# First expert layers in the last stage: three split passes or one 32-bit product

**Profile.** How to read it: one execution, slowest core, us unless ns; L and a number is a source line. 1 busy time by engine, 2 the same in 40 slices (tenths; PEclk the granted TensorE clock), 3 DMA queues, 4 the chain that set the end, 5 groups by cost and what they waited for, 6 DMA issues and landing times. The chain is left out here.

```text
span 1896.2 us, 49161 instructions
## 1 busy us (share of the span) xinstructions
PE 1780.6 (94%) x15940; PEld 1328.1 (70%) x15941; DVE 1433.9 (76%) x3546; ACT 1171.5 (62%) x3365; POOL 272.1 (14%) x506
## 2 busy tenths in 40 slices
PE   4989999999779999999999999999999999979997
PEld 2436777777556777777777777777777777767776
DVE  5984777777768888888888888888888888744445
ACT  1114888888527676777676767777677767633441
POOL 2212222121200100101001000010010000001552
PEclk9995999999859999999999999999999999989999
DMA  2007000000220100101001001010010100031224
GB/s 63 1 0 107 2 0 0 0 0 0 61 73 24 46 23 22 45 22 42 25 22 44 22 25 42 22 43 24 22 44 22 39 28 19 20 95 35 76 66 149
DMA packets 78964, 67.10 MB, mean 35 GB/s; under 512 B 15289, under 2 KB 67138, under 8 KB 78914
## 3 DMA queue, kind: packets, MB, share of 16 engines
q1 hardware_dynamic: 74562, 57.42, 10.3%
q0 software_dynamic: 4352, 9.05, 1.4%
HBM read 22.25 MB, written 18.25 MB: 21 GB/s over the span
## 5 line engine op out<-in xcount | busy, mean ns | idle before, releaser
L1331 DVE TENSOR_REDUCE smin<-psum 128x1 f32<-128x768 f32 (+7 forms) x512 | 369.0, 752 | 109.5 <-PE psum L1155 106.5
L1447 ACT ACTIVATE prob_long<-psum,smin 128x1024 f32<-128x1024 f32 (+3 forms) x256 | 243.8, 953 | 140.2 <-DVE smin L1331 140.1
L1171 PE MATMUL psum<-ident,prob_long 128*128 128x128 f32 x1664 | 235.9, 277 | 9.7 <-ACT probT_short L1456 9.3
L659 ACT ACTIVATE prob<-psum,smin 128x128 f32<-128x128 f32 x512 | 183.2, 385 | 89.2 <-DVE smin L608 89.2
L1171 PEld LDWEIGHTS psum<-ident,prob_long 128*128 128x128 f32 x1664 | 184.2, 141 | 37.8 <-issue 32.2
L1189 PE MATMUL psum<-probT_long,v 128*64 128x256 f32 (+1 forms) x1792 | 207.8, 371 | 0.0
L1456 ACT ACTIVATE probT_long<-psum 128x512 f32<-128x512 f32 x256 | 152.4, 595 | 87.7 <-PE psum L1171 85.5
L1340 DVE TENSOR_SCALAR prob_long<-prob_long,recip 128x1024 f32<-128x1024 f32 (+3 forms) x256 | 171.0, 668 | 9.1
L1189 PEld LDWEIGHTS psum<-probT_long,v 128*64 128x64 f32 x1792 | 122.9, 136 | 61.2 <-issue 16.4
L1152 PE MATMUL psum<-kh,qh 64*128 64x512 f32 (+3 forms) x768 | 157.2, 405 | 3.4 <-ACT prob_long L1447 2.1
L1347 DVE COPY probT_long<-psum 128x512 f32<-128x512 f32 (+3 forms) x256 | 124.8, 488 | 36.2 <-PE psum L1171 34.7
(11 more groups left out here) (247 smaller groups left out, 3656.8 us busy)
## 6 DMA issues: line engine op xcount, KB each, us to landing
xsb<-xT SPq DMA_DIRECT2D x33, 512.0 KB, 3.1
ws<-wqk SPq DMA_DIRECT2D x33, 256.0 KB, 2.3
rows_of_slots<-zero SPq DMA_DIRECT2D x9, 528.0 KB, 7.7
xg<-rows_of_slots SPq DMA_DIRECT2D x18, 264.0 KB, 2.6
rows<-rows_of_tokens SPq DMA_DIRECT2D x64, 64.0 KB, 1.8
yg<-results_of_tokens SPq DMA_DIRECT2D x16, 256.0 KB, 4.2
rows_of_tokens<-xn SPq DMA_DIRECT2D x8, 256.0 KB, 2.3
out_x<-x SPq DMA_DIRECT2D x8, 256.0 KB, 2.9
```

The costliest lines, as they stand in the source:

```text
L659: last = nc.scalar.activation(prob[:, h, :], bS[g % 2][:, (h % Q4) * P:(h % Q4 + 1) * P], ACT.Exp, bias=smin[:, h:h + 1], scale=-1.0, accu ...
L1171: last = nc.tensor.transpose(bank[:, (k - first) * P:(k - first + 1) * P], prob[j % 2][:, h, k * P:(k + 1) * P], core.ident[:])
L1331: nc.vector.tensor_reduce(smin[:, j, h:h + 1], logit_bank(j, h)[:, 0:n], AX.X, ALU.min).then_inc(smin_ready, 1)
L1447: nc.scalar.activation(prob[j % 2][:, h, 0:n], logit_bank(j, h)[:, 0:n], ACT.Exp, bias=smin[:, j, h:h + 1], scale=-1.0, accum_out=sums[:, ...
```

**Old kernel.**

| what | value |
| --- | --- |
| time, median of 3 runs | 1899.7 us (1897.59 to 1900.13) |
| the profiled execution | 1897.97 us, span 1896.2 us |
| TensorE busy over the span | 1780.6 us (94%) |
| VectorE, ScalarE busy | 1433.9 us (76%), 1171.5 us (62%) |
| TensorE busy, 1790 to 1830 us | 37.00 of 40 us |
| VectorE, ScalarE busy, 1790 to 1830 us | 18.08, 17.53 of 40 us |
| TensorE, share of the chain that ended last | 9% of the span |

**Task.**

```python
def _ffn(x, w1, w2, w3):
    return jax.nn.silu(x @ w1.T) * (x @ w3.T) @ w2.T
...
for i in range(sw1.shape[0]):
    shared = shared + _ffn(xf, sw1[i], sw2[i], sw3[i])
logits = xf @ router_w.T + expert_bias
rw, sel = jax.lax.top_k(logits, TOPK)
rw = jax.nn.softmax(rw.astype(jnp.float32), axis=-1).astype(x.dtype)
...
def body(acc, ew):
    e1, e3, e2, cw = ew
    acc = acc + cw[:, None] * _ffn(xf, e1, e2, e3)
    return (acc, None)
```

**Change tried.** The first layers take the 32-bit weights and rows as they are, in one product each. The copies into high and low parts in this stage go, with their buffers and semaphores: five pairs of weight copies, and a pair of row copies in each step becomes one copy out of PSUM. `xT`, the 32-bit tokens, stays allocated into this stage; `xh` and `xl` are freed before it.

```diff
-                    nc.tensor.matmul(bank[:], wh[:, E + s, hs], m.xh[:, cols], start=True, stop=False)
-                    nc.tensor.matmul(bank[:], wh[:, E + s, hs], m.xl[:, cols], start=False, stop=False)
-                    last = nc.tensor.matmul(bank[:], wl[:, E + s, hs], m.xh[:, cols], start=False, stop=True)
+                    last = nc.tensor.matmul(bank[:], w13[:, E + s, hs], m.xT[:, cols], start=True, stop=True)
...
                 if b == 0:
-                    pe.wait_ge(bl_out, it + 1)
+                    pe.wait_ge(bt_out, it + 1)
...
-                high = wh[:, we, :].rearrange("p a h -> p (a h)")
-                low = wl[:, we, :].rearrange("p a h -> p (a h)")
-                nc.tensor.matmul(bank[:], bh[:, u, rows], high, start=True, stop=False)
-                nc.tensor.matmul(bank[:], bh[:, u, rows], low, start=False, stop=False)
-                nc.tensor.matmul(bank[:], bl[:, u, rows], high, start=False, stop=True).then_inc(rh_done, 1)
+                nc.tensor.matmul(bank[:], bt[:, u, rows], w13[:, we, :].rearrange("p a h -> p (a h)"), start=True, stop=True).then_inc(rh_done, 1)
...
-            pe.wait_ge(w_low, 1)
+            pe.wait_ge(w_in[SPLITS[0]], 2 * 16)
...
-            pe.wait_ge(w_low, NE // 2)
+            for n in SPLITS[1:]:
+                pe.wait_ge(w_in[n], 2 * 16)
...
-                act.wait_ge(w_in[n], 2 * 16)
-                nc.scalar.activation(wh[:, es, :], wraw[:, es, :], ACT.Copy).then_inc(w_high, 1)
...
-                nc.scalar.activation(bh[:, u, :], bX[u][:], ACT.Copy).then_inc(bh_out, 1)
+                nc.scalar.activation(bt[:, u, :], bX[u][:], ACT.Copy).then_inc(bt_out, 1)
...
-                nc.vector.tensor_tensor(wl[:, es, :], wraw[:, es, :], wh[:, es, :].bitcast(F32), ALU.subtract).then_inc(w_low, 1)
...
-                nc.vector.tensor_tensor(bl[:, u, :], bX[u][:], bh[:, u, :].bitcast(F32), ALU.subtract).then_inc(bl_out, 1)
```

More of the change, by code:

```diff
@@ L1539, in sb @@
             return ctx.enter_context(nc.sbuf_tensor(name, shape, dt))
-        wh = sb("w13h", [P, NE, 2 * HID], F32R); wl = sb("w13l", [P, NE, 2 * HID], F32R)
+        w13 = sb("w13", [P, NE, 2 * HID])
         w2 = sb("w2s", [P, NE, NH, C])
-        wraw = sb("ewraw", [P, NE, 2 * HID])
         which = sb("which", [1, BLOCKS]); past = sb("past", [1, BLOCKS, E - 1]); eidf = sb("eidf", [1, BLOCKS])
@@ L1549, in swiglu_experts @@
         xg = sb("xg", [P, 2, BG_, ROW])
-        bh = sb("bh", [P, 2, BG_ * P], F32R); bl = sb("bl", [P, 2, BG_ * P], F32R)
+        bt = sb("bt", [P, 2, BG_ * P])
         rs = sb("rs", [P, 2, HID]); rg = sb("rg", [P, 4, HID])
@@ L1558, in swiglu_experts @@
         gathered = sems(nc, ctx, " ".join(f"gathered{n}" for n in range(YR)))
-        (w2_in, w2s_in, stored, own, which_made, eid_ready, w_high, w_low, h_done, sg_ready, g_ready, y_done, x_done, mixed) = sems(
-            nc, ctx, "w2_in w2s_in stored own1 which_made eid_ready w_high ew_low h_done sg_ready g_ready ey_done ex_done mixed")
+        (w2_in, w2s_in, stored, own, which_made, eid_ready, h_done, sg_ready, g_ready, y_done, x_done, mixed) = sems(
+            nc, ctx, "w2_in w2s_in stored own1 which_made eid_ready h_done sg_ready g_ready ey_done ex_done mixed")
         (named,) = sems(nc, ctx, "named1")
-        (turned, bh_out, bl_out, rh_done, rs_ready, rg_ready, rt_done, rt_out, ro_done, r_out) = sems(
-            nc, ctx, "turned2 bh_out bl_out rh_done rs_ready rg_ready rt_done rt_out ro_done r_out")
+        (turned, bt_out, rh_done, rs_ready, rg_ready, rt_done, rt_out, ro_done, r_out) = sems(
+            nc, ctx, "turned2 bt_out rh_done rs_ready rg_ready rt_done rt_out ro_done r_out")
         bH1, bH3, bY = core.bank[0:2], core.bank[2:4], core.bank[4:6]
@@ L1577, in _ @@
                     src = io[w][:, 2 * n * HID:(2 * n + 2) * HID] if 2 * n < E else io[sw]
-                    sp.dma_start(wraw[:, es, i * HID:(i + 1) * HID], src.rearrange("d (e h) -> d e h", e=2)).then_inc(w_in[n], 16)
+                    sp.dma_start(w13[:, es, i * HID:(i + 1) * HID], src.rearrange("d (e h) -> d e h", e=2)).then_inc(w_in[n], 16)
                 if 2 * n == E:
@@ L1681, in turn_rows @@
                 pe.wait_ge(rows_in[u], 16 * (it // 2) + 16)
-                after(pe, bh_out, it - 1)
-                after(pe, bl_out, it - 1)
+                after(pe, bt_out, it - 1)
                 for b in range(BG_):
@@ L1766, in _ @@
         def _(act):
-            def high(n):
-                es = slice(2 * n, 2 * n + 2)
-                act.wait_ge(w_in[n], 2 * 16)
-                nc.scalar.activation(wh[:, es, :], wraw[:, es, :], ACT.Copy).then_inc(w_high, 1)
             def shared(first, last):
@@ L1777, in shared, with keep_rows @@
                     nc.scalar.activation(sg[:, i % 2, :], bH1[i % 2][:], ACT.Silu).then_inc(sg_ready, 1)
-                    if first == 0 and i in (1, 3, 5, 7):
-                        high(SPLITS[(i + 1) // 2])
-            def high_rows(it, u):
+            def keep_rows(it, u):
                 act.wait_ge(turned, it + 1)
                 after(act, rh_done, BG_ * (it - 1))
-                nc.scalar.activation(bh[:, u, :], bX[u][:], ACT.Copy).then_inc(bh_out, 1)
+                nc.scalar.activation(bt[:, u, :], bX[u][:], ACT.Copy).then_inc(bt_out, 1)
             def gate(it, b):
@@ L1807, in step @@
                 if not (isinstance(it, int) and it == GR - 1):
-                    high_rows(it + 1, 1 - u)
+                    keep_rows(it + 1, 1 - u)
                 gate(it, 2)
@@ L1811, in step @@
                 gate(it, 3)
-            high(SPLITS[0])
             shared(0, FS)
-            high_rows(0, 0)
+            keep_rows(0, 0)
             steps_ended(act, GR, step)
@@ L1861, in which_expert @@
                 nc.vector.tensor_copy(eid[:, 1:, 0:BG_ // 2], by[:, 0:GR - 1, BG_ // 2:]).then_inc(eid_ready, 1)
-            def low_rows(it, u):
-                dve.wait_ge(bh_out, it + 1)
-                nc.vector.tensor_tensor(bl[:, u, :], bX[u][:], bh[:, u, :].bitcast(F32), ALU.subtract).then_inc(bl_out, 1)
             def gated(it, b):
@@ L1889, in step @@
                 gated(it, 1)
-                if not (isinstance(it, int) and it == GR - 1):
-                    low_rows(it + 1, 1 - u)
                 gated(it, 2)
@@ L1897, in _ @@
             dve.wait_ge(which_made, 2)
-            low(0)
             which_expert()
@@ L1904, in _ @@
                 gate(n, 1)
[L1905 to L1908, removed]
             add(FS * NSH - 1)
-            low_rows(0, 0)
             steps_ended(dve, GR, step)
@@ L1955, in program @@
         with ExitStack() as c1:
-            m.xh = c1.enter_context(nc.sbuf_tensor("xh", [P, T], F32R))
-            m.xl = c1.enter_context(nc.sbuf_tensor("xl", [P, T], F32R))
+            m.xT = c1.enter_context(nc.sbuf_tensor("xT", [P, T], F32))
             m.slot = c1.enter_context(nc.sbuf_tensor("slot", [P, 2, NT], I32))
@@ L1963, in program @@
             c2 = c1.enter_context(ExitStack())
+            m.xh = c2.enter_context(nc.sbuf_tensor("xh", [P, T], F32R))
+            m.xl = c2.enter_context(nc.sbuf_tensor("xl", [P, T], F32R))
             m.wqk = c2.enter_context(nc.sbuf_tensor("wqk", [P, H1 // 2, 4, P], F32R))
@@ L1968, in program @@
             m.xs = c2.enter_context(nc.sbuf_tensor("xsb", [P, S], F32))
-            m.xT = c2.enter_context(nc.sbuf_tensor("xT", [P, T], F32))
             m.causal, m.earlier, m.every = [c2.enter_context(nc.sbuf_tensor(n, [P, P], BF16)) for n in ("causal", "rank_of", "every")]
```

**Effect.** About level: a run takes 0.42% more time than it did.

The change makes the kernel slower: 1907.55 us median (1904.43 to 1909.24, 5 runs) against 1899.7 us, ratio 1.0042, 95% interval [1.0028, 1.0057]. The profiled execution took 1904.43 us, its span is 1902.7 us.

The account below looks back on a forecast made before the run. The prediction took TensorE to bound the last stage. Longer unsplit products add 10 us, waits for the split of 1.5 us and up to 1 us come back, net +8: 1907.5 us, range 1902 to 1914.

Parts of the forecast that it names:

- TensorE sets the time of the last stage: Last stage: TensorE is busy about nine tenths of the time, and the chain that ended last runs over its products.
- the removed copies lie mostly off the path: Last stage: ScalarE and VectorE are half idle, so the split copies the change removes are mostly off the path.
- an unsplit product takes 0.86 us: First stage: two unsplit 32-bit products of the same size run from 61.21 to 62.93 us, 0.86 us each.
- the cost term, "+10": Last stage's first-layer products: 64 shared at 0.86 - 0.78 add 5 us, 72 routed at 0.86 - 0.79 add 5 us.
- back come the waits for the split: Last stage: 1.5 us regained before routed products for the low rows, and up to 1 us at the stage's start.
- The issue idle before the routed products: Where expert numbers are read into registers, after the second-layer products: 6.7 us of issue idle stay.
- the way to a faster kernel (1892 us): Routed products: 8.9 us of idle goes, unsplit product no longer than 0.80 us, about 1892 us; chance of faster 0.07.

**Why the prediction was right, and where it was wrong.**

The forecast was 1907.5 us, slower, with 1902 to 1914 us as the range, and 1907.55 was measured. It said that TensorE sets the time of the last stage, that an unsplit 128x512 product takes it longer than three split passes, and that the removed copies lie mostly off the path: +10 us for the products, about 2 us back from waits, +8 in all. Direction and mechanism hold; the sum does not, and its nearness to the median is partly luck. The stage grew by 11.67 us in the trace, where +8 was forecast, and the measured +7.85 us is some 4 us short of that; two further comparisons gave +11.6 and +11.9 us.

The main cause of the slowdown is the length of the unsplit 128x512 product on TensorE, the engine that sets the time of the last stage. With every first-layer product unsplit and all copies of the split still made and waited for, the kernel took 1907.9 us against 1896.26 (+11.6, ratio 1.0066 [1.0044, 1.0087]), as much as the whole change in a second comparison (1908.9 against 1897.03, +11.9). With only the shared products unsplit it was +5.1 us, with only the routed ones +5.7.

That an unsplit product takes 0.86 us, read from the first stage, was right: 0.86 in the routed section, 3.44 for the four of a shared expert. Taking the three passes of a product with the waits between them (0.78 us in the shared experts) and not bare was right too. Twelve passes in a row would take 11 x 0.233 + 0.32 = 2.88 us, but the three-pass form took 3.13 for an expert, and with a fourth pass added to each product an expert grew by only 0.69 us, where four passes at 0.233 are 0.93.

The Trainium skill, "FP8 and Floating Point Precision", section "TensorE Precision Notes", says that true 32-bit products go through the array in four passes. The trace does not count passes, but its times fit that rule: the unsplit product leaves two records 0.43 us apart, and a split pass follows the one before it after 0.23 us.

The step that failed is the cost term, "+10": 64 shared products at 0.08 us more each, and 72 routed ones at 0.07. In the trace it was 4.51 + 6.28 + 1.94 = +12.7 us in the first shared, the routed and the second shared section of the stage. In the shared sections, forecast at 5, it was 6.4 us. The second-layer product that follows takes 1.78 us to the next first-layer product (1873.69 to 1875.47) where it took 1.71 before (1862.63 to 1864.34), about 1.1 us over 16 experts. And the forecast's 0.78 us does not hold for the first eight products of a section: the trace before has them from 1856.68 to 1862.63 us in the second shared section, 0.74 us each, and the change made these eight 0.99 us longer at full clock. In the first section they ran partly at the lower clock, and took 9.07 us (1668.31 to 1677.38) against 7.65 (1674.25 to 1681.90), +1.42. These are the starts in the trace before:

```profile
1674.25 0.76 PE L1652 MATMUL psum<-xh,w13h 128*128 128x512 f32 x1 [7.68 <-DMA w2s<-in_sw2T]
...
1681.90 1.95 PE L1662 MATMUL psum<-w2s,g 128*128 128x128 f32 x16
...
1856.68 0.47 PE L1652 MATMUL psum<-xh,w13h 128*128 128x512 f32 x1 [1.42 <-DVE ys L1883]
...
1870.01 0.49 PE L1652 MATMUL psum<-xh,w13h 128*128 128x512 f32 x1 [0.59 <-DVE g L1836]
```

The last of these lines hides a part of the cost: once, in the second shared section, the kernel before waited 0.59 us for a gated hidden value, and that expert took 5.44 us where the others took 4.83. The changed kernel has no such wait. In the routed section, forecast at 5, it was 6.28 us: the two transposes between products stretch too, from 1801.80 - 1801.66 = 0.14 us to 1841.42 - 1841.20 = 0.22, which waits elsewhere in the step absorb only in part.

The step "back come the waits for the split" was mis-sized as well. It counted 1.5 us before the routed products, for the low part of the rows, and up to 1 us at the start of the stage. The 1.5 us wait for the low rows became a 1.4 us wait for the whole rows, so 0.1 us came back instead of 1.5. The start of the stage was 0.8 us shorter in the trace (8.84 to 8.07 us), but its length varies by as much: kernels that still split the shared weights waited 8.43 to 8.84 us there, those with nothing or only the high part to make 7.50 to 8.54. The tail was 0.3 us shorter. With all low parts and VectorE's part of the splitting removed but three passes kept, the time did not move: 1896.09 against 1896.26, ratio 1.0000 [0.9990, 1.0010].

The issue idle before the routed products, in which TensorE waited for nothing that the profile shows, was to stay, and it did: 6.7 us in both. So the way to a faster kernel (1892 us), which needed all 8.9 us of idle before the routed products to go, was not taken; they are 8.8 us.

A stage that is 11.7 us longer appeared as 7.85 us, and that is no lasting gain of the change. The first comparison has an interval of 5.3 to 10.8 us. In the second the change cost 11.9 us (8.7 to 15.2), with the changed kernel 1.35 us above its first median and the kernel before 2.7 us below (1897.03 against 1899.7; 1896.26 in the comparison with the other variants). In the first two profiles the attention, the stage ahead of the last, ended at 1665.41 us before and at 1660.24 with the change, 5.17 us apart; over eight profiles that do the same work up to there it ended anywhere from 1660.24 to 1667.39 us. The granted clock differs in step. Windows from 150 to 200 us, first of the kernel before:

```profile
150.00:200.00 50.00, 49.23 (x452) 37.27 (x453) 26.61 (x59) 28.29 (x129) 6.93 (x12) 0.62 0.59 73
```

then of the changed one:

```profile
150.00:200.00 50.00, 48.98 (x516) 36.83 (x520) 30.11 (x67) 31.80 (x146) 7.50 (x15) 0.72 0.59 72
```

and of the kernel with four passes, which ended the attention latest:

```profile
150.00:200.00 50.00, 48.62 (x429) 36.06 (x428) 25.24 (x56) 25.79 (x117) 6.91 (x12) 0.58 0.60 78
```

The mean granted clock (the column before the DMA share) is 0.62, 0.72 and 0.58. Two records of one line of GpSimd, with the same attention work between their starts, show what this is worth. Timeline of GpSimd and the window from 180 to 190 us, first of the kernel before:

```profile
178.87 1.48 POOL L588 TENSOR_TENSOR qe<-qT,qmask 128x512 f32<-128x512 f32 x1
194.59 1.48 POOL L588 TENSOR_TENSOR qe<-qT,qmask 128x512 f32<-128x512 f32 x1
180.00:190.00 10.00, 10.00 (x83) 7.82 (x73) 4.38 (x10) 5.16 (x23) 0.34 (x1) 0.51 0.01 2
```

then of the changed one:

```profile
178.14 1.48 POOL L588 TENSOR_TENSOR qe<-qT,qmask 128x512 f32<-128x512 f32 x1
190.05 1.48 POOL L588 TENSOR_TENSOR qe<-qT,qmask 128x512 f32<-128x512 f32 x1
180.00:190.00 10.00, 10.00 (x134) 7.71 (x134) 6.25 (x15) 6.89 (x32) 0.78 (x3) 0.95 0.01 2
```

From start to start it is 15.72 us, with a granted clock of 0.51 from 180 to 190 us, and 11.91 with 0.95: 3.81 of the 5.17 us. The eight profiles fall into two groups here, four of 11.9 us and four of 15.7 to 15.9, and the changed kernel stands in both, with 11.91 us in its first profile and 15.90 in its second. So when the clock came back is chance, and not the change's doing. The rest of the spread is there mostly before this stretch, which begins anywhere from 175.59 to 181.28 us. The runs behind the medians are not profiled, so why the kernel before was 2.7 us slower in the first comparison than in the second stays open.

**What to carry to other kernels.**

When TensorE sets the time, price a product by its start-to-start distance in place, with its waits, and the replacement by the same shape elsewhere in the trace; here 0.78 and 0.86 us gave the right sign and most of the size. Read what follows the product as well: here it grew with it. The copies that fed the split cost next to nothing here, where their engines were half idle, and a wait on one of them is gained only if nothing else arrives as late: ask who is next in line. Before a few us of a whole run are put down to a stage, cut the trace at a mark ahead of that stage, and compare a second time.

**What the runs showed of the hardware that was not expected.**

Two split passes of 512 columns start 0.233 us apart at full clock ((3.82 - 0.32) / 15 in a shared expert with four passes a product). Two records of an unsplit product start 0.43 us apart, that is 0.215 for each of four passes if it has four. The Trainium skill, "TensorE: Matmul & The Clock Gate", section "Back-to-back issue gap", gives about 216 ns for 512 columns as the gap of an isolated matmul, and about 131 ns in a sustained stream. The 0.215 us agrees with the first of the two figures, the split passes are 17 ns above it, and no first-layer product or pass here comes near the second. No run here tells where the 17 ns come from.

The first split pass after a product of another kind is 0.09 us longer (0.32 against 0.23). Two transposes take 0.22 us to a 32-bit product behind them, and 0.14 to a split pass. The kernel with four passes has both in one trace: 1784.27 to 1784.49 us ahead of a second layer, 1786.32 to 1786.46 ahead of a split pass.

The stage starts at the lower clock, and the longer products cost more there (+1.42 us for the first eight, against +0.99 at full clock). Windows of the changed kernel:

```profile
1667.00:1672.00 5.00, 3.69 (x5) 1.66 (x6) 0.00 (x0) 0.00 (x0) 0.00 (x0) 0.50 0.77 203
1672.00:1677.00 5.00, 5.00 (x13) 2.10 (x12) 1.88 (x3) 1.79 (x3) 0.00 (x0) 0.94 1.12 339
```

TensorE had waited 6.9 us for weights before, the granted clock was 0.50 (1.2 GHz) as it resumed, and rose to 1.00 (2.4 GHz) within the second window, whose mean is 0.94. In one of eight profiles, the second of the changed kernel, the clock fell to 0.50 once more, after the routed section, and cost 3.1 us.
